# Attention with split weights: the weight roundings placed behind the step's exponential on ScalarE

## The edit

The two output weight roundings (steps 10 and 12) and the two query weight roundings (steps 14 and 0) stand behind the exponential of their step in ScalarE's program; nothing else is altered.

```diff
                     if S is not None:
                         out_hi(S, (n - OUT) // GROUP)
+                    act.wait_ge(neg_max_ready, N + 1)
+
+                    if not first or n >= 2:
+                        act.wait_ge(probs_split, N - 1)
+                    h, s = n % GROUP, n // GROUP
+                    nc.scalar.activation(probs[n % 2], SCORE[n % 2], ACT.Exp, scale=rq_now[:, h * TT + s:h * TT + s + 1],
+                                         bias=neg_max[:, n % 4:n % 4 + 1], accum_out=row_sum[:, n:n + 1])\
+                        .then_inc(probs_ready, 1)
                     if n in (10, 12):
                         wo_part(g, n // 2 - 5)
                     if n == 14 and has_wq:
                         wq_part(g + 2, 0)
                     if n == 0 and has_q and not first:
                         wq_part(g + 1, 1)
-                    act.wait_ge(neg_max_ready, N + 1)
-
-                    if not first or n >= 2:
-                        act.wait_ge(probs_split, N - 1)
-                    h, s = n % GROUP, n // GROUP
-                    nc.scalar.activation(probs[n % 2], SCORE[n % 2], ACT.Exp, scale=rq_now[:, h * TT + s:h * TT + s + 1],
-                                         bias=neg_max[:, n % 4:n % 4 + 1], accum_out=row_sum[:, n:n + 1])\
-                        .then_inc(probs_ready, 1)
```

More of the change, by code:

```diff
@@ L658, in attention @@
                         out_hi(S, (n - OUT) // GROUP)
[L659 to L664, removed]
                     act.wait_ge(neg_max_ready, N + 1)
@@ L672, in attention @@
                         .then_inc(probs_ready, 1)
+                    if n in (10, 12):
+                        wo_part(g, n // 2 - 5)
+                    if n == 14 and has_wq:
+                        wq_part(g + 2, 0)
+                    if n == 0 and has_q and not first:
+                        wq_part(g + 1, 1)
                     if n == 7 and not has_q:
```

## What the kernel has to compute

```python
q = rms_norm((latents @ Wq) by head, q_norm_w)
k = rms_norm((kv @ Wk) by head, k_norm_w)
v = (kv @ Wv) by head
scores = einsum('bhgqd,bhkd->bhgqk', qg, k) * scale
probs = softmax(scores)
out = einsum('bhgqk,bhkd->bhgqd', probs, v)
return out @ Wo
```

## Baseline

| what | value |
|---|---|
| median of 3 runs | 984.31 us (982.76 to 987.41) |
| the profiled execution: its time, its span | 979.09 us, 976.9 us |
| TensorE (PE) busy | 892.2 us, 91% |
| VectorE (DVE) busy | 764.8 us, 78% |
| ScalarE (ACT) busy | 635.9 us, 65% |
| GpSimd (POOL) busy | 220.3 us, 23% |
| exponential, L670 ACT x128 | mean 992 ns, idle before it 84.7 us, 82.3 us of it ended by the negated maximum |
| score products, L957 PE x384 | idle before them 3.4 us, 3.3 us of it ended by the exponential |
| products of halves, L737 PE x2640 | idle before them 36.7 us |
| granted TensorE clock, mean | 0.987 |

### Its profile

The page is one execution under the profiler, slowest core; times in us unless marked ns, Lnnn a source line. Parts: engine busy times, 40 slices in busy tenths (PEclk is TensorE's granted clock), DMA queues, the critical chain, the costliest instruction groups (busy, mean ns, idle before and its releaser), DMA issues.

```text
span 976.9 us, 14210 instructions
## 1 busy us (share of the span) xinstructions
PE 892.2 (91%) x4248; PEld 424.1 (43%) x4248; DVE 764.8 (78%) x1358; ACT 635.9 (65%) x928; POOL 220.3 (23%) x147
## 2 busy tenths in 40 slices
PE   0898999999999977899999999999999878999998
PEld 0343444444445433454444445454544434434443
DVE  5899698999766466888788887888888875777776
ACT  4675788888457567777777787777777725333331
POOL 0000000000000005444545445454545520000000
PEclk9998999999999989999999999999999998999999
DMA  7622244333201007886777767876679761222301
GB/s 288 197 70 92 65 129 129 85 108 97 75 1 65 1 17 158 171 159 135 167 143 145 168 129 160 172 156 135 125 145 184 151 194 65 97 97 97 110 19 44
DMA packets 221588, 115.86 MB, mean 119 GB/s; under 512 B 203632, under 2 KB 203632, under 8 KB 221552
## 3 DMA queue, kind: packets, MB, share of 16 engines
q1 hardware_dynamic: 221552, 115.41, 49.3%
HBM read 64.01 MB, written 1.05 MB: 67 GB/s over the span
## 4 chain that ended last, share of the span: by engine, by line
issue 59%; POOL 20%; PE 17%; DVE 2%; ACT 1%; DMA 1%; POOLq 0%; SPq 0%; DVEq 0%; ACTq 0%
POOL arena L434 20%; PE psum L737 17%; DMA arena<-wo 1%; ACT arena L440 1%; DVE arena L1403 0%; DVE arena L1494 0%; POOLq L433 0%; DVE arena L1138 0%; SPq L369 0%; ACT arena L670 0%; DVE arena L1336 0%; DVE row_max L1376 0%; DVE bn L1121 0%; DVE arena L1395 0%; DVE arena L1503 0%
## 5 line engine op out<-in xcount | busy, mean ns | idle before, releaser
L737 PE MATMUL psum<-arena 128*128 128x512 f16 x2640 | 602.5, 381 | 36.7 <-DVE arena L1330 8.7
L737 PEld LDWEIGHTS psum<-arena 128*128 128x128 f16 (+1 forms) x2640 | 255.1, 98 | 350.4 <-issue 54.8
L434 POOL TENSOR_TENSOR arena<-arena 128x768 f16<-128x768 f32 x128 | 218.8, 1709 | 566.8 <-ACT arena L440 566.8
L440 ACT ACTIVATE arena<-arena 128x768 f16<-128x768 f32 (+2 forms) x212 | 192.6, 925 | 91.3 <-DVE arena L1500 72.4
L670 ACT ACTIVATE arena<-psum,neg_max,rq_now 128x768 f32<-128x768 f32 x128 | 127.0, 992 | 84.7 <-DVE neg_max L1385 82.3
L1376 DVE TENSOR_REDUCE row_max<-psum 128x1 f32<-128x768 f32 x128 | 122.1, 954 | 52.1 <-PE psum L958 51.4
L1169 DVE SCALAR_TENSOR_TENSOR arena<-arena 128x768 f32<-128x768 f32 x168 | 148.4, 952 | 12.3 <-ACT arena L491 11.7
L957 PE MATMUL psum<-arena 128*128 (+1 forms) x384 | 133.2, 382 | 3.4 <-ACT arena L670 3.3
L491 ACT ACTIVATE arena<-arena,curve_b 128x1536 f32<-128x1536 int32 (+1 forms) x84 | 127.6, 1567 | 3.4 <-DVE arena L1169 2.6
L440 ACT ACTIVATE arena<-psum 128x512 f16<-128x512 f32 (+3 forms) x126 | 72.2, 586 | 77.8 <-PE psum L737 66.8
L958 PE MATMUL psum<-arena 128*128 (+1 forms) x384 | 105.2, 274 | 0.0
(11 more groups left out here) (124 smaller groups left out, 551.2 us busy)
## 6 DMA issues: line engine op xcount, KB each, us to landing
arena<-experts SPq DMA_DIRECT2D x20, 768.0 KB, 4.4
arena<-codes SPq DMA_DIRECT2D x14, 768.0 KB, 6.0
arena<-absmax SPq DMA_DIRECT2D x28, 384.0 KB, 5.1
arena<-wq SPq DMA_DIRECT2D x8, 1024.0 KB, 6.0
arena<-wo SPq DMA_DIRECT2D x16, 512.0 KB, 4.3
arena<-ctx_t SPq DMA_DIRECT2D x1, 2048.0 KB, 12.4
arena<-wv SPq DMA_DIRECT2D x1, 2048.0 KB, 17.0
arena<-ctx SPq DMA_DIRECT2D x2, 1024.0 KB, 19.4
```

What stands on the lines that cost most here:

```text
L434: pool.tensor_tensor(lo, probs[n % 2], hi, ALU.subtract).then_inc(probs_split, 1)
L440: nc.scalar.activation(o, i, ACT.Copy, scale=scale).then_inc(done, 1)
L737: m = nc.tensor.matmul(o, lhs(a, k), rhs(b, k), start=first and n == 0, stop=last and n == total - 1)
```

## Expected

TensorE was taken to set the pace in attention, with slack on ScalarE. Terms of 0.7, 0.3 and 0.3 us gave 1.3 us in each of six groups, 8 us, less a quarter, 6 us: 990.5 us, range 983.5 to 996.5.

## On the chip

New time over old: 1.0041, so close to no change.

With all four roundings behind the exponential the kernel takes 987.14 us in the median of 20 runs (983.03 to 993.17), against 984.06 us before (20 runs, 978.12 to 987.41). The ratio is 1.0041, with a 95% interval of 1.0025 to 1.0056: 4.0 us slower (984.06 x 0.0041), between 2.5 and 5.5. The medians alone lie 3.1 us apart.

The account below looks back on a forecast made before the run.

Parts of the forecast that it names:

- slower by over 0.5%: Whole kernel: outcome class for a time more than 0.5% above before, given a chance of 0.60.
- within 0.5%: Whole kernel: outcome class for a time within 0.5% of before, given a chance of 0.31.
- What counts is when the rounding ends, not when the exponential starts: Attention: VectorE's second half of a query weight needs ScalarE's rounding first; TensorE waits 5.9 us for it in six waits.
- At step 14 the rounding ends 0.7 us later: Step 14: rounding ends near 626.4, VectorE starts 0.7 us later, added directly to TensorE's wait of 1.01 us.
- 0.2 us for the exponential's row sum: Step 14: time allowed for the row sum after the 0.99 us exponential, before the rounding of 1.07 us.
- At step 0 the rounding follows the exponential, 0.3 us: Step 0 of next group: rounding, formerly within the exponential's wait, ends near 633.7, where L1330 began at 633.38: 0.3 us.
- The output weight's first half, 0.3 us: Output weight's first half: as much as step 0 allowed, since its step has the same order; nothing for the second.
- The sum: All terms together: 1.3 us in each of six groups, 8 us, reduced to 6 us for later slack.
- a quarter for slack: Whole kernel: a quarter taken off the 8 us for what later slack absorbs, leaving 6 us.
- The rival: Step 12: exponential runs in the output weight's transfer wait, saving 0.8 us a group, 978 us; faster by over 0.5%: 0.09.

## Review

### Why the prediction was right, and what was mis-sized

The prediction was 990.5 us, with 983.5 to 996.5, and slower by over 0.5% as the likeliest outcome. The kernel took 987.14 us, 0.41% more than before (0.25 to 0.56%). The direction holds, and the size is about two thirds of what was forecast (4.0 us where 6 were expected). The outcome lies in the class "within 0.5%", which had been given the smaller chance, 0.31 against 0.60.

**The main cause.** At step 14 of each head group, ScalarE's rounding of the query weight stands behind a 0.99 us exponential, so VectorE's remainder of that weight starts 0.54 us later, measured from the instruction ahead of the swapped pair (2.55 us against 2.01, mean of four turns), and TensorE idles for it before the next group: 1.71 us in place of 1.15. A turn of the loop over head groups went from 55.10 to 55.94 us, and TensorE was busy for 53.2 us of either. That wait is 0.57 of the 0.84 us. Two shorter ones, also for VectorE, are the rest: 0.13 us at step 12 and 0.15 at the end of step 1. With the rounding of step 14 alone behind the exponential the kernel was 0.44% slower (0.17 to 0.71%); with the two output weight roundings alone behind it the ratio was 1.0000 (0.9978 to 1.0021).

**What counts is when the rounding ends, not when the exponential starts.** Right. ScalarE no longer stood waiting for the output weight's transfer (10.9 us before in the stretch from 420 to 830 us), and its wait for the negated row maximum grew by 20.0 us. An exponential that comes sooner only waits for the next maximum sooner. The late remainder holds up what stands behind it on VectorE. The row maximum of step 15 started at 637.23 us, as that remainder (636.08 us, 1.23 us long) was ending, with no idle time between. The Trainium skill says in "PSUM — Partial Sum Buffer", section "Engine vs sequencer instructions", that the queues of ScalarE, VectorE and GpSimd are strictly first in, first out. By that rule the trace agrees: the row maximum did not pass the remainder.

**At step 14 the rounding ends 0.7 us later, and TensorE, which already waits there, pays it directly.** Right in mechanism, too large by 0.2 us. The swap gave 0.54 us. The sum had allowed 0.2 us for the exponential's row sum between exponential and rounding, and that was not spent: the rounding started 0.97 us behind the exponential's start (634.98 - 634.01), while the row sum was still being read. TensorE's wait grew by 0.57 us. The rounding of step 12 ahead of it also started 0.15 us later (4.47 us behind the issue of its load against 4.33), where the sum had nothing, but TensorE had by then been held up 0.13 us itself. "Directly" was too simple: when the waited-for product was moved one step later, TensorE waited for later instructions instead, up to 1.94 us for VectorE's remainder of the attention output, and the kernel got slower, not faster (0.97% with the old order of the roundings, 1.8% with the new). VectorE's order passes the delay on by itself.

**At step 0 the rounding follows the exponential, 0.3 us.** Right in mechanism, half in size. The remainder started 2.06 us behind the exponential's start and not 1.92, 0.14 us later, again less than forecast by the unspent row sum. TensorE's wait for it went from 0.13 us (what is left of a turn) to 0.28.

**The output weight's first half, 0.3 us.** It was allowed by likeness to step 0 and not read from its own rows. VectorE's remainder of it started 0.12 us later behind the instruction ahead of it (0.72 us against 0.60), and TensorE waited 0.70 us and not 0.57 at step 12, 0.13 us. The roundings of the output weight alone made no difference in the time that could be measured, and 0.29 us in a turn.

**The sum.** It was 1.3 us in a turn less a quarter for slack, 1.0 us. The three terms measured 0.57, 0.15 and 0.13 us, together 0.85, and the turn grew by 0.84: slack absorbed nothing. The terms were too large, mostly by the row sum's 0.2 us in each, and the quarter taken off made good for most of that by luck. Six turns of 0.84 us are 5.0 us in the profiled pair, and 4.0 us (2.5 to 5.5) were measured over the kernel.

**The rival,** a gain from the exponential running in the wait of step 12, has nothing for it: with the output weight roundings alone behind it a turn was 0.29 us longer, not 0.8 us shorter. That later probabilities were the cost is not borne out either: at step 12 TensorE's wait is put down to the transposing DMA, but the product starts 0.46 us behind the end of VectorE's remainder of the attention output in both kernels.

What stays open: a turn was 55.94 us also with the rounding of step 14 alone behind the exponential, though the two other waits hardly grew there. In that run ScalarE still waited for the output weight's second half, and it landed later: its rounding started 4.60 us behind the issue of the load in the mean, against 4.33 before. 0.27 us of the turn stand there. The later start reaches TensorE: before, a turn in which it was 4.12 us had a wait of 1.01 us at the group's end, and one with 4.59 us a wait of 1.43. Whether the later landing comes with the order of the roundings or with the execution was not tried, so the full change's 0.84 us may hold some of it too.

### What to carry to other kernels

When two instructions trade places on an engine with slack, ask who waits for each, and how long the waiting engine can stand: an earlier result is worth nothing if its reader waits for something else, and a later one costs its lateness at once if its reader, here VectorE, has its own work queued behind it. Take each moved instruction's term from its own rows; here one of four carried two thirds of the cost, and an allowance for a row sum that overlaps the next instruction made every term too large. And a wait that the profile shows on the pacing engine need not be a gap that can be closed, as the product that waited was also filling time. The engine that a profile names for a wait is worth a check: where the same instruction of another engine ends the same 0.45 to 0.49 us ahead in every turn, with the name and without it, that instruction is the likelier cause.

### What the runs showed of the hardware

In some turns TensorE's granted clock fell behind its wait at the end of a head group, and in the turn below that cost more than the wait, about 3 us. In the slowest kernel (TensorE's product with the first half of the query weight one step later, and all four roundings behind the exponential) that wait was 1.94 us, and one end of a group went like this, in windows of 1.7 us; the first column of busy time is PE's, and the granted clock is the third number from the end of each row:

```profile
582.00:583.70 1.70, 1.09 (x13) 0.72 (x13) 1.23 (x2) 1.70 (x3) 0.26 (x1) 1.00 1.13 210
583.70:585.40 1.70, 0.56 (x4) 0.16 (x2) 1.67 (x4) 0.51 (x2) 1.69 (x1) 0.94 0.92 175
585.40:587.10 1.70, 0.91 (x3) 0.36 (x4) 1.36 (x5) 1.57 (x3) 0.00 (x0) 0.50 0.89 309
587.10:588.80 1.70, 1.70 (x6) 0.60 (x5) 1.45 (x4) 0.35 (x1) 1.62 (x1) 0.50 1.17 193
...
590.50:592.20 1.70, 1.70 (x6) 0.64 (x5) 1.23 (x1) 0.71 (x1) 0.91 (x1) 0.55 0.94 174
592.20:593.90 1.70, 1.70 (x11) 0.88 (x9) 0.42 (x1) 0.00 (x0) 1.03 (x1) 1.00 0.00 0
```

TensorE was busy for 1.09 us of the first window and 0.56 us of the second, in which the clock began to fall. Then it ran at 0.50 of full speed, the lower of its two levels (1.2 and 2.4 GHz), with six matmuls in a window where eleven fit at full speed. The turn with this stretch took 59.49 us, where turns of the same kernel at full clock took 56.48 and 56.32. The Trainium skill says in "TensorE: Matmul & The Clock Gate", section "Part 1: The HAM clock gate (the "warmup" mystery)", that the clock is at one of two levels, the lower one after an idle stretch. By that rule the trace agrees on the levels and on the order, the fall following the wait; but TensorE was not idle throughout, it still worked for 0.56 us of the 1.7 us in which the clock began to fall.

The drop did not come in every turn, though the waits were alike. This kernel was 1.8% slower with only 0.4 us more in a full-clock turn than the same kernel with the old order of the roundings, which was 0.97% slower. In its profile four of six turns had a clock of 0.94 to 0.97 and took 57.55 to 59.49 us, in the other's two of six, with 57.01 and 57.22 us; the mean granted clock of the runs was 0.974 against 0.981, and 0.985 for the kernel before. Between the kernel before and the change itself the clock plays no part that can be seen: the mean over the runs is 0.985 for both.
